# First batch's routing in quads two to four of the second batch's attention, its 48 scatters singly behind signals of TensorE

### Which function is being tuned?

```python
scores = jax.nn.sigmoid(x @ gate_w)                 # 32 experts
topk_w, topk_i = jax.lax.top_k(scores, 6)
topk_w = topk_w / (jnp.sum(topk_w, axis=-1, keepdims=True) + 1e-20)
combine = jnp.sum(one_hot(topk_i, 32) * topk_w[..., None], axis=1)
g = jnp.einsum('td,edf->tef', x, wg); u = jnp.einsum('td,edf->tef', x, wu)   # f = 96
routed = jnp.einsum('tef,efd,te->td', silu(g) * u, wd, combine)
out = routed + silu(x @ sg) * (x @ su) @ sd         # shared expert, 192 wide
x = layernorm(x + out)
```

### Which lines change?

The first batch's routing moves ahead: `turn` and `logits` from quad four to quad two, `shares`, `best`, `others` from quad six to quad three, `pick`, `rank`, `slots` from quad seven to quad four, where `rank` takes a pair of banks in place of a single one. The 48 scatters become 48 units of one scatter each: 20 in quad five, 20 in quad six, 8 in quad seven, one at every half place from 0.3 on. Each of them waits on GpSimd for the signal of TensorE that was the latest one planned at its place. `experts` and the loads of weights stay where they are. The other two parts of the routing still scatter in fours with no such wait.

```diff
-                def scatter(first):
-                    for i in range(first, first + 4):
+                def scatter(first, n, after):
+                    for i in range(first, first + n):
                         scattered[b].event("many", i)
-                    do("many_scatter", part=part, first=first)
+                    do("many_scatter", part=part, first=first, n=n, after=after)
...
-                            scatter=[lambda i=i: scatter(i) for i in range(t0 * TOP_K, (t0 + n) * TOP_K, 4)])
+                            scatter=[lambda i=i: scatter(i, 4, ()) for i in range(t0 * TOP_K, (t0 + n) * TOP_K, 4)],
+                            scatter_singly=[lambda i=i: scatter(i, 1, (latest["PE"],))
+                                            for i in range(t0 * TOP_K, (t0 + n) * TOP_K)])
...
-                if quad == 4:
+                if quad == 2:
                     first = (latest["PE"],)
                     second_route.append(plan_many_route(0, M.x_turned[0], lambda: first))
                     parts = [lambda part=part: part(take, give) for part in (*second_route[0]["turn"], second_route[0]["logits"])]
                     return [(0.5 + 1.2 * n, part) for n, part in enumerate(parts)]
+                route = second_route[0]
+                if quad == 3:
+                    shares, best, others = route["scores"]
+                    return [(4.6, shares), (6.6, best), (8.6, others)]
+                if quad == 4:
+                    return [(0.1, route["pick"]), (0.4, lambda: route["rank"](take, give)), (2.6, route["slots"])]
+                singly = route["scatter_singly"]
+                if quad == 5:
+                    return [(0.3 + 0.5 * n, part) for n, part in enumerate(singly[0:20])]
                 if quad == 6:
...
-                    shares, best, others = second_route[0]["scores"]
-                    return [(1, bring_early), (4.6, shares), (6.6, best), (8.6, others)]
+                    return [(1, bring_early)] + [(0.3 + 0.5 * n, part) for n, part in enumerate(singly[20:40])]
...
-                route = second_route[0]
-                places = [(0.1, route["pick"]), (0.4, lambda: route["rank"](take_single, give_single)), (2.6, route["slots"])]
-                places += [(2.7, part) for part in route["scatter"]]
+                places = [(0.3 + 0.5 * n, part) for n, part in enumerate(singly[40:48])]
                 places += [(2.3, bring), (5, lambda: route["experts"](take_single, give_single)), (6.4, first_shared)]
...
-            def many_scatter(part, first):
+            def many_scatter(part, first, n, after):
                 b = PARTS[part][0]
+                for e in after:
+                    q.wait_ge(*e)
                 q.wait_ge(*clear)
                 q.wait_ge(routed, ml, part, "row")
                 q.wait_ge(routed, ml, part, "where")
-                for i in range(first, first + 4):
+                for i in range(first, first + n):
```

### Where does the old version spend its time?

How to read it: one execution, slowest core, us unless ns; L and a number is a source line. 1 busy time by engine, 2 the same in 40 slices (tenths; PEclk the granted TensorE clock), 3 DMA queues, 4 the chain that set the end, 5 groups by cost and what they waited for, 6 DMA issues and landing times.

```text
span 1697.6 us, 29173 instructions
## 1 busy us (share of the span) xinstructions
PE 1364.3 (80%) x10928; PEld 889.7 (52%) x10928; DVE 1066.4 (63%) x2783; ACT 845.7 (50%) x1232; POOL 552.4 (33%) x666
## 2 busy tenths in 40 slices
PE   6477837776899997899988988999982765898896
PEld 5233523434688774454555454455431433888885
DVE  6767787776533558787856757787860351544476
ACT  2578538674433432477743746676751310454451
POOL 6476155554111031111100100010127064455561
PEclk9599968888999996699988997899985667999998
DMA  2591000012211000000000000000133152555776
GB/s 86 191 358 40 1 0 1 1 47 82 68 63 38 16 26 16 1 2 2 2 1 1 2 1 1 2 2 2 64 120 131 58 208 86 172 171 174 227 236 232
DMA packets 69088, 124.50 MB, mean 73 GB/s; under 512 B 7318, under 2 KB 55126, under 8 KB 67928
## 3 DMA queue, kind: packets, MB, share of 16 engines
q1 hardware_dynamic: 56664, 85.92, 15.6%
q0 software_dynamic: 12288, 36.72, 5.9%
HBM read 60.22 MB, written 62.39 MB: 72 GB/s over the span
## 4 chain that ended last, share of the span: by engine, by line
PE 53%; DVE 23%; ACT 9%; another core or an unknown queue 5%; issue 5%; POOL 2%; DMA 2%; SPq 0%; POOLq 0%; ACTq 0%; DVEq 0%
PE psum L2300 9%; PE psum L2183 8%; PE psum L2273 6%; PE psum L2488 5%; PE psum L2395 5%; PE psum L2244 4%; ACT probs L2604 4%; DVE probs L2880 4%; PE psum L2416 3%; PE psum L2511 3%; PE psum L2287 2%; DVE neg_max L2863 2%; PE psum L349 2%; DVE psum L2860 2%
## 5 line engine op out<-in xcount | busy, mean ns | idle before, releaser
L2604 ACT ACTIVATE probs<-psum 128x1024 f32<-128x1024 f32 (+1 forms) x480 | 438.7, 942 | 235.5 <-PE psum L2287 137.6
L2860 DVE CUSTOM_DVE_ANT_0 psum<-psum,stage 128x512 f32<-128x512 f32 (+3 forms) x512 | 286.9, 619 | 70.9 <-PE psum L2244 70.7
L2273 PE MATMUL psum<-qt,kt 32*128 32x512 f32 (+6 forms) x1152 | 244.0, 457 | 66.0 <-ACT probs L2604 22.4
L2244 PE MATMUL psum<-kt,qt 32*128 32x512 f32 (+3 forms) x768 | 217.3, 458 | 23.4 <-DVE neg_max L2860 16.0
L2273 PEld LDWEIGHTS psum<-qt,kt 32*128 32x128 f32 (+1 forms) x1152 | 108.3, 200 | 229.3 <-issue 110.5
L2880 DVE TENSOR_TENSOR probs<-probs 128x1024 f32<-128x1024 f32 (+1 forms) x136 | 170.4, 1297 | 61.6 <-ACT probs L2604 61.3
L2300 PE MATMUL psum<-probs,v 128*32 128x256 f32 (+3 forms) x2048 | 177.4, 447 | 0.5 <-POOL probs L3401 0.5
L354 POOL TENSOR_SCALAR q_rows<-neg_max 128x16 fp32r<-128x16 f32 x32 | 7.0, 220 | 516.4 <-DVE neg_max L2870 343.3
L3470 POOL DMA_INDIRECT results<-sp_y,sp_row x128 | 123.7, 966 | 115.4 <-ACT sp_y L2663 64.8
L2244 PEld LDWEIGHTS psum<-kt,qt 32*128 32x128 f32 x768 | 103.2, 197 | 54.6 <-DVE neg_max L2860 31.6
L2863 DVE TENSOR_REDUCE neg_max<-psum 128x1 f32<-128x256 f32 (+3 forms) x256 | 111.2, 483 | 19.8 <-PE psum L2244 19.3
(11 more groups left out here) (331 smaller groups left out, 2677.3 us busy)
## 6 DMA issues: line engine op xcount, KB each, us to landing
many_x<-blank SPq DMA_DIRECT2D x2, 10240.0 KB, 50.0
sp_xs<-many_x SPq DMA_DIRECT2D x64, 320.0 KB
sp_w<-in_sparse SPq DMA_DIRECT2D x8, 1280.0 KB, 7.3
x_turned<-results SPq DMA_DIRECT2D x8, 768.0 KB
sp_back<-results SPq DMA_DIRECT2D x8, 768.0 KB, 9.1
sorted_x<-blank SPq DMA_DIRECT2D x2, 1152.0 KB, 7.4
sorted_y<-y SPq DMA_DIRECT2D x18, 128.0 KB, 1.7
rows<-in_x SPq DMA_DIRECT2D x4, 512.0 KB, 7.6
```

The source lines that it names most:

```text
L2244: scored_max[i] = pe.matmul(psum[:, base:base + (k1 - k0) * P], A.qt[rows, q_slot, tile * P:(tile + 1) * P], A.kt[rows, k_slot, k0 * P:k1 ...
L2273: inst = pe.matmul(psum[:, base - early:base + QCH - q0], A.kt[rows, k_slot, key * P:(key + 1) * P], A.qt[rows, q_slot, c * QCH + q0 - ear ...
L2604: act.activation(dst, view, ACT.Exp if A.softmax else ACT.Square).then_inc(exped.by(A.layer, b, quad, c, step, h0), 1)
L2860: inst = dve.tensor_tensor_reduce(src, src, causal_bf[:, (4 - cols) * P:4 * P], -1.0, -MASKED, ALU.add, ALU.min, dst)
```

### What were the times without the change?

| | |
|---|---|
| median of 3 runs | 1711.16 us (1706.53 to 1711.78) |
| profiled execution, span from first to last instruction | 1697.6 us |
| the median above that span | 13.6 us |
| mean granted TensorE clock in it | 0.873 |

### What was expected?

TensorE was taken to set the end on the whole, with quad seven stalled by back-to-back scatters. Terms -50 + 9.5 + 12 = -28.5 on 1697.6 gave 1669, plus 13.6 carried over: 1683 us, own range 1668 to 1700.

### What happened to the run time?

Change in run time: -1.0%.

The changed kernel takes 1691.65 us (median of 7 runs, 1688.03 to 1703.75), the kernel before 1711.78 beside it on the same chip (7 runs, 1706.53 to 1718.42): ratio 0.9896, 95% interval 0.9868 to 0.9924, so 20 us or 1.04% faster. Forecast was 1683, with 1668 to 1700 as its own range. The profiled execution took 1689.66 us with a span of 1687.6, so only 2.1 us lie around that span. The traced execution of before, at 1697.6, was therefore a quick one: with some 2 us around it, it lies under the lowest timed run of that kernel (1703.91). Stretches are compared from here on, not spans: ahead of quad two of the second batch, in code that the change doesn't touch, whole traces already differ by ten microseconds (that quad begins at 1083.0 in before and at 1093.5 in e4).

The account below looks back on a forecast made before the run.

Parts of the forecast that it names:

- Quad seven: Second batch's last attention quad: loses the scatter stall and routing work in front, 50 us less, so 45; bounds 45 to 54.
- Quads two and three: Two takes turns and logits, 7.5 us more; three takes shares, best and others, nothing under VectorE's slack, otherwise 3.7.
- Quad four: Loses turns, gains pick, rank, slots; a 7 us wait for rank's pair of banks; 40.2 us against 38.15 before.
- the 2.5 for slots: In quad four, slots hold up VectorE's maxima once more, partly caught up in the step without maxima: 2.5 us.
- quad four over 45: A listed sign in the profile after that would show the prediction wrong: quad four longer than 45 us.
- Quads five and six: Twenty spaced scatters each cost TensorE 6 us a quad, 12 together; estimate between 6.8 and 21.8 for both.
- the slower rival: Scatters catch up behind cut(15), the stall returns in quads five and six at 1.41 us each; 1727 us, chance 0.14.
- Free scatters: Rival: spaced scatters in quads five and six cost nothing, giving 1671 us; chance 0.18.
- 15 harmless microseconds: Argument for no scatter cost: TensorE works at its usual pace for the long run's first 15 us or so.
- GpSimd as the bound: Rival: scatters up to 1.65 us overfill GpSimd in the 30.7 us quads, costing some 16 us; 1687 us, chance 0.10.
- The profiled execution's own stall: Rival: the stall exists only when profiled, so the trace shrinks and timed runs don't gain; 1718 us, chance 0.08.
- the 13.6 us: Excess of the timed median, 1711.16, over the profile's 1697.6 us span, carried over into the forecast time.

Follow-up runs that it names:

- e4: Changed kernel with the 48 single scatters at the same places but without the wait on TensorE's latest signal; 1728.20 us, ratio 1.0102 to the kernel before.
- e3: Changed kernel with the routing's VectorE work spread over quads two to four, rank later and in a single bank; 1685.30 us, ratio 0.9864.
- e2: Changed kernel plus 56 needless filler matmuls in quad four's idle piece of TensorE; 1692.57 us, ratio 0.9915.
- e6: As e3, but rank with its pair of banks at 0.4 of quad four and slots at 2.6, as in the changed kernel; 1696.94 us, ratio 0.9898.
- e1: Changed kernel with its 48 scatters back in fours in quad seven, without waits on TensorE, the routing still moved; 1729.22 us, ratio 1.0107.
- e10: e8 plus the two later runs of 24 scatters issued two at a time behind TensorE's signals, the last behind the first expert gates; 1656.26 us, ratio 0.9668.
- e8: e3 with the first batch's 48 scatters further apart: 13 in quad five, 16 in six, 19 in seven; 1677.56 us, ratio 0.9781.

### Why was the prediction right, and where its terms were off?

**Quad seven** (−50 forecast): 94.8 to 46.48, 48.3 gained, and no piece without releaser. Right, with its size.

**Quads two and three** (+7.5 and 0): +7.5 and +1.3, inside the bound of 3.7.

**Quad four is the step that was mis-sized.** The mechanism was as written: rank takes a pair, the next score waits for L3039, 7 us forecast, 7.26 measured. The sum of 40.2 left out that the clock could fall in this quad. TensorE's 388 matmuls took 29.2 us in a plain quad and with rank's two 39.46 here, at 0.68: 10 us that stand in no term. Idle time grew by 7.5 us (8.9, against 1.4 in a plain quad), hardly more than the wait; the 2.5 for slots is not found beside it. Quads two to four cost 19.0 in place of 9.5. The prediction counted clock only where it would be given back, in quad seven; e3 gets 9.5 of those microseconds back by placing the same instructions elsewhere. What makes the clock fall there stays open (e2, e6). The sign "quad four over 45" was the one that came.

**Quads five and six** (+12, 6 each): +10.7 and +2.8, 13.5 together, by other ways than forecast. The wait itself was costed at nothing because a filled path "can't outrun" TensorE. It can, where GpSimd is late: behind cut(15) the signals are long passed, and the 7.5 us of the two stalls are what the slower rival described, on a small scale. Quad six came out lower since shares, best and others had cost 2.1 us there (30.5, against 28.38 in e1), which I had put at nothing. Against e1 the 40 scatters cost 15.6. That 13.5 came so near to 12 is luck: the stalls were not in the term, nor was what quad six got back.

**The slower rival** was the nearest danger: with the waits removed (e4), each scatter costs 1.15 us, over the 1.0 from which it was to decide, and the kernel is slower than before. **Free scatters** fall at this spacing: 0.39 us each with signals. Wider apart they can come close, as the 0.08 each in quad five of e10. The argument for them, 15 harmless microseconds, was a misreading of busy time (e1). The rule behind them, of the Trainium skill, SBUF — State Buffer, section "SBUF: two separate sides", that transfers and compute engines can't slow each other, would leave the engines at their pace beside the scatters; in e1 and e4 they stand for pieces of up to 27.8 and 6.2 us. What the rows show is signals that come late; whether the ports of that section have a part in it no run shows. **GpSimd as the bound** falls: it is busy 24.0 of quad five's 41.4 us, its 20 scatters there took 0.97 us each, and ahead of five of the six behind the run at cut(15) it waited for TensorE (0.63 to 2.02 us). **The profiled execution's own stall**: timed medians moved with the traces (1.0107 for e1, 0.9896 for the change). All of these executions left a record, though; whether one without it stalls alike is not shown.

**What was carried**: the 13.6 us were not work around the span, 2.1 us are; the traced execution was a quick one. The forecast change was −28.5, measured are −20 by the medians and −15.8 by quads two to seven; the difference of 4 is within the spread of single executions (1688.03 to 1703.75). By the quads the terms were 12.7 us too hopeful: 9.5 in quads two to four, 1.5 in five and six, 1.7 in seven. The 5.7 us by which the stretch behind them is longer in this trace are not the change's to explain: the kernels with the same code there (before and e1 to e6, e8) took 359.2 to 364.7.

What in the path between GpSimd's scatters and the other engines fills up stays open; no run here varies the size of a scatter.

### What carries over to other kernels?

A long run of indirect scatters is a cost to every engine that waits for signals: hand them out one by one, each behind a signal of the engine that they would stop, and leave a gap behind any work that holds their own engine up, or they catch up in a run. To judge whether such a run does harm, don't go by TensorE's busy time alone: long matmuls filled 14.45 of 16.51 us here while ScalarE was late already. Look at the idle pieces of every engine. A wait put at the start of a dense matmul stretch can cost more than its length: quad four lost 7.5 us of idle time and 10 more at the lower clock. Place work that holds a bank where the next user of the bank is far away.

### What was not expected of the hardware?

The granted clock fell to 0.50 and stayed there for 25 to 30 us with TensorE busy for nearly all of them (quad four of after, quad six of e8). The amount of idle time in front doesn't by itself tell the cases apart: in quad six of the changed kernel TensorE was busy only 1.56 to 1.83 of each 2.5 us for 10 us running, and the clock stayed at 1.00:

```profile
1247.89:1250.39 2.50, 1.77 (x22) 1.26 (x22) 1.11 (x6) 1.49 (x3) 1.38 (x2) 1.00 0.98 389
1250.39:1252.89 2.50, 1.56 (x18) 0.88 (x18) 2.46 (x12) 0.79 (x3) 1.50 (x2) 1.00 0.98 387
```

Six scatters 1.26 to 1.38 us apart are enough to hold up other engines (e4): ScalarE is late by 4.8 us within nine of the first, and TensorE by 4.43 with it.
